# The first graph of a four-layer graph network: its queries taken in halves, two guard scores moved ahead of the values, one mask tile moved to ScalarE

### What is the reference?

```python
x = _layernorm(x + _L0_gnn_ref(x, adj, L0_gnn_Wq, L0_gnn_bq, L0_gnn_Wk, L0_gnn_Wv, L0_gnn_bv), axis=-1)
# _L0_gnn_ref, one head, DH = 128, NEG = -10000.0:
q = hidden_states @ Wq.T + bq
k = hidden_states @ Wk.T
v = hidden_states @ Wv.T + bv
scores = jnp.einsum('bhqd,bhkd->bhqk', q * SCALE, k)
scores = scores + (1.0 - attention_mask)[:, None, :, :] * NEG
probs = jax.nn.softmax(scores, axis=-1)
ctx = jnp.einsum('bhqk,bhkd->bhqd', probs, v)
```

### What does the change do?

The first graph's `q` is evicted from PSUM by ScalarE in two halves of 512 columns, and cast to bf16 by VectorE in two halves: the first after two mask tiles, the second after the first four guards. Guard scores 0 and 1 stand ahead of `v` in the ring and on TensorE; guard scores 0 to 3 need the first half of `qb`, guard score 4 the second. VectorE makes mask tiles 0 to 2 in place of 0 to 3; ScalarE makes tile 3 ahead of `v`'s eviction, tiles 4 to 6 behind it, and tile 7 after the first exponential. The definitions of the three new semaphores are left out below.

```diff
+EARLY_MASKS = 3
...
-            seq += of(0, ("q", 0), ("v", 0)) + of(0, *[("s", t) for t in range(5)])
+            seq += of(0, ("q", 0), ("s", 0), ("s", 1), ("v", 0), ("s", 2), ("s", 3), ("s", 4))
...
-            def make_late_first_maskb():
-                act.wait_ge(maskb_made, T // 2)
-                for t in range(T // 2, T):
+            def make_late_first_maskb(tiles):
+                if tiles[0] == EARLY_MASKS:
+                    act.wait_ge(maskb_made, EARLY_MASKS)
+                for t in tiles:
...
                     if g.base == 0:
                         take_query_weights()
+                        act.wait_ge(first_q_full, 1)
+                        act.activation(qT[:, 0:512], src[:, 0, :], ACT.Identity, bias=bqcol[:, :], scale=SCALE)\
+                            .then_inc(first_q_read, 1)
+                        act.wait_ge(full["q"], 1)
+                        act.activation(qT[:, 512:N], src[:, 1, :], ACT.Identity, bias=bqcol[:, :], scale=SCALE)\
+                            .then_inc(read["q"], 1)
+                        return
...
                 if kind == "first":
-                    for name in ("q", "v"):
-                        take_group(kind, g, name, 0)
-                    make_late_first_maskb()
+                    take_group(kind, g, "q", 0)
+                    make_late_first_maskb([3])
+                    take_group(kind, g, "v", 0)
+                    make_late_first_maskb([4, 5, 6])
...
                         if kind == "first":
+                            if n == 0:
+                                make_late_first_maskb([7])
...
-            def make_early_first_maskb():
-                for t in range(T // 2):
+            def make_early_first_maskb(tiles):
+                for t in tiles:
...
                 if kind == "first":
                     cast_x(g)
-                    make_early_first_maskb()
-                    cast_q(g)
+                    make_early_first_maskb(range(0, 2))
+                    dve.wait_ge(first_q_read, 1)
+                    dve.tensor_copy(qb[:, 0:512], qT[:, 0:512]).then_inc(first_qb_made, 1)
+                    make_early_first_maskb(range(2, EARLY_MASKS))
                 finish = g.base > 1
                 guards(kind, g, range(0, 4))
                 if kind == "first":
+                    dve.wait_ge(read["q"], 1)
+                    dve.tensor_copy(qb[:, 512:N], qT[:, 512:N]).then_inc(qb_made, 1)
                     guards(kind, g, range(4, T))
...
                         last = pe.matmul(s[:, c, :], wqk[:, :], xT[:, c * 512:(c + 1) * 512], start=True, stop=True)
+                        if g.base == 0 and c == 0:
+                            last.then_inc(first_q_full, 1)
...
                 if t == 0:
                     pe.wait_ge(xb_made, g.count(1, 1))
+                    if g.base == 0:
+                        pe.wait_ge(first_qb_made, 1)
+                if t == (T // 2 if g.base == 0 else 0):
                     pe.wait_ge(qb_made, g.count(1, 1))
...
-                    for name in ("q", "v"):
-                        project(kind, g, name)
-                    for t in range(5):
+                    project(kind, g, "q")
+                    guard_scores(kind, g, 0)
+                    guard_scores(kind, g, 1)
+                    project(kind, g, "v")
+                    for t in range(2, 5):
                         guard_scores(kind, g, t)
```

More of the change, by code:

```diff
@@ L268, in gnn_kernel @@
         qb_made = sem("qb_made")
+        first_q_full = sem("first_half_of_first_q_full")
+        first_q_read = sem("first_half_of_first_q_read")
+        first_qb_made = sem("first_half_of_first_qb_made")
         maskb_made = sem("maskb_made")
```

### What does the profiler show before the change?

How to read it: one execution, slowest core, us unless ns; L and a number is a source line. 1 busy time by engine, 2 the same in 40 slices (tenths; PEclk the granted TensorE clock), 3 DMA queues, 4 the chain that set the end, 5 groups by cost and what they waited for, 6 DMA issues and landing times.

```text
span 850.8 us, 25413 instructions
## 1 busy us (share of the span) xinstructions
PE 808.2 (95%) x10860; PEld 672.6 (79%) x10875; DVE 706.7 (83%) x1639; ACT 618.5 (73%) x736; POOL 295.2 (35%) x309
## 2 busy tenths in 40 slices
PE   6988999999999999999999999999999999996895
PEld 3765799867997689867998679976899679983794
DVE  5438887999879897989979898799879989796995
ACT  4755784987769785787768877597758977686862
POOL 0222541336223432326313362144423253225502
PEclk9999999999999999999999999999999999999898
DMA  7953127570469426491474704684154912660110
GB/s 277 180 121 68 55 76 103 100 150 17 117 95 143 107 73 110 68 178 50 125 104 86 164 1 127 102 139 111 50 126 58 193 52 76 96 108 26 51 29 25
DMA packets 167137, 83.70 MB, mean 98 GB/s; under 512 B 136656, under 2 KB 153808, under 8 KB 167024
## 3 DMA queue, kind: packets, MB, share of 16 engines
q1 hardware_dynamic: 159488, 66.87, 38.4%
q0 software_dynamic: 7392, 14.68, 10.0%
q10 hardware_dynamic: 144, 0.52, 0.2%
HBM read 58.85 MB, written 4.33 MB: 74 GB/s over the span
## 4 chain that ended last, share of the span: by engine, by line
PE 85%; DVE 9%; issue 3%; ACT 2%; DMA 0%; POOL 0%; POOLq 0%; DVEq 0%; ACTq 0%
PE ring L1331 22%; PE Z L1295 13%; PE ring L1261 13%; PE Z L1348 13%; PE ring L1308 11%; PE ring L1255 3%; PE ring L1364 3%; DVE ring L815 2%; PE ring L1196 2%; PE ring L1182 2%; ACT qT L655 1%; DVE x L993 1%; DVE cmat L868 1%; PE ring L1220 1%; PE Z L1331 1%
## 5 line engine op out<-in xcount | busy, mean ns | idle before, releaser
L682 ACT ACTIVATE steps<-sjrow,steepsi 128x1024 bf16<-128x1024 f32 x256 | 274.5, 1138 | 92.4 <-DVE cmat L868 70.2
L868 DVE TENSOR_TENSOR cmat<-steps,adj 128x1024 f16<-128x1024 bf16 x184 | 155.9, 892 | 35.8 <-PE ring L1331 21.4
L1295 PEld LDWEIGHTS Z<-vv,probs 128*128 128x128 f32 x1024 | 123.2, 192 | 21.4 <-issue 17.2
L1331 PE MATMUL ring<-vparts,cmat 128*128 128x66 bf16 x4224 | 134.8, 193 | 0.1
L1331 PEld LDWEIGHTS ring<-vparts,cmat 128*128 128x128 f16 x4224 | 133.3, 97 | 0.4 <-issue 0.2
L1261 PE MATMUL ring<-qT,xT 128*128 128x512 f32 x256 | 124.3, 608 | 0.6 <-DVE smax L815 0.6
L1295 PE MATMUL Z<-vv,probs 128*128 128x129 f32 x1024 | 123.4, 275 | 0.0
L504 POOL TENSOR_SCALAR vareps<-meanvar 128x4 f32<-128x4 f32 x64 | 14.7, 229 | 253.6 <-DVE meanvar L889 253.6
L698 ACT ACTIVATE probs<-ring 128x1024 f32<-128x1024 f32 x64 | 65.4, 1022 | 50.8 <-PE ring L1261 43.9
L1308 PE MATMUL ring<-vparts,adj 128*128 128x132 bf16 x1536 | 94.0, 222 | 0.0
L1308 PEld LDWEIGHTS ring<-vparts,adj 128*128 128x128 f16 x1536 | 93.3, 96 | 0.1
(11 more groups left out here) (133 smaller groups left out, 1305.0 us busy)
## 6 DMA issues: line engine op xcount, KB each, us to landing
sjrow<-sj_rows SPq DMA_DIRECT2D x31, 512.0 KB, 4.1
adj<-in_adj_dram POOLq DMA_DIRECT2D x14, 1024.0 KB, 11.1
cmat<-in_adj_dram SPq DMA_DIRECT2D x8, 512.0 KB, 7.7
x<-in_x_dram SPq DMA_DIRECT2D x8, 512.0 KB, 4.2
out_dram<-x SPq DMA_DIRECT2D x16, 256.0 KB, 2.4
xT<-in_xT_dram SPq DMA_DIRECT2D x7, 512.0 KB, 4.8
adjT<-adj SPq DMA_TRANSPOSE x64, 3.5
cmat<-adj SPq DMA_TRANSPOSE x56, 4.3
```

The costliest lines, as they stand in the source:

```text
L682: act.activation(steps[:, n % STEPS, :], sjrow[:, h % 2, :], ACT.Relu, bias=steepsi[:, t, h:h + 1], scale=STEEP).then_inc(step_made, 1)
L868: dve.tensor_tensor(c_of[:, t, :], steps[:, n % STEPS, :], adjs[o.parity][:, t, :], ALU.min)\
L1295: last = pe.matmul(zq[:, q, 0:D + 1], probs[:, n % 2, j, q * P:(q + 1) * P], vv[:, kt, :], start=kt == 0 and q % 2 == 0, stop=kt == T - 1, ...
L1331: last = pe.matmul(s[:, jt, 0:VW], c_of[:, t, jt * P:(jt + 1) * P], vparts[:, t, h, part, :], start=t == 0 and part == 0, stop=t == T - 1 ...
```

### How long did it take before?

| | |
|---|---|
| median of 3 runs | 854.04 us |
| the profiled execution: time | 852.56 us |
| the profiled execution: span | 850.8 us |
| TensorE matmul busy | 808.2 us (95%) |
| VectorE busy | 706.7 us (83%) |
| ScalarE busy | 618.5 us (73%) |
| GpSimd busy | 295.2 us (35%) |
| chain that ended last | PE 85%, DVE 9%, issue 3%, ACT 2% |
| mean granted TensorE clock | 0.989 of full |

### Faster or slower?

The kernel needs nearly the same time, 0.34% more.

The changed kernel takes 857.32 us (median of 16 runs, 854.73 to 860.06) against 854.4 us of the kernel before (16 runs, 853.3 to 856.1): ratio 1.0034, 95% interval 1.0024 to 1.0044, so 2.9 us slower (2.1 to 3.8). The profiled execution took 856.81 us, its span is 855.0 us. The profiled execution of before, at 852.56 us, is 1.8 us under its own median, so the two spans say 4.2 us where the medians say 2.9; what the change does is read from the first 30 us of the traces. Three single executions, of 1029, 2168 and 2952 us, are left out of all that follows; the first is a profiled one of the kernel with TensorE's gap filled, and its mean granted clock was 0.75.

A forecast was written before the change was run, and what follows sets the result against it. The prediction took TensorE to bound the kernel, with 85% of the chain, and summed a serial loss of 0.45 us and a clock loss of 1.7 us to 2.2 us slower: 856.2 us, range 854.2 to 857.4.

The forecast's parts named there:

- the front sets the end: TensorE runs without a pause from st 1's masks at 20.81 us through the first graph's scores, so any shift carries on.
- The gain in front: The first four subtractions on VectorE end near 17.6 us, 2.0 us sooner, with guard score 0 starting at 9.97 us.
- The serial run: On TensorE, guard score 4, st 0's product and masks and guard score 5 take 3.25 us serially: 0.45 us lost.
- The clock: TensorE idles from about 13.8 to 18.0 us, then 3.4 us pass at 1.2 GHz: a loss of 1.7 us.
- ScalarE's extra mask tiles: The mask tile moved to ScalarE and tile 7 behind the first exponential cost only ScalarE time that it has.
- The sum: Whole kernel: 0.45 + 1.7 = 2.2 us slower, 856.2 us; chance 0.62 for slower by over 0.2%.
- The strongest way to the other side: Clock stays up over TensorE's gap, front a few tenths shorter: 854.3 us, no change; chance 0.32 for within 0.2%.

### Why was the prediction right, and which terms were off?

The main cause of the loss is the place of one cast. Guard score 4 needs the second half of the bf16 queries, VectorE casts that half only behind the first four guards, and guard score 4 stands ahead of st 0, the first tile of real scores, in TensorE's order. With the cast moved forward to behind the first row maximum, and everything else of the change kept, the kernel took 853.09 us, 0.9979 of before (0.9970 to 0.9988); with the late cast alone put into the kernel before, it took 857.81 us, 1.0039 (1.0024 to 1.0054), against 1.0034 (1.0024 to 1.0044) for the whole change.

**That the front sets the end** held. The prediction said that TensorE runs without a pause from the masks of st 1 on, so that whatever delays them delays the end. In the first trace st 1's product came 3.77 us later than before, and the second graph's first product, 58 us further on, 3.49 us later; in a second trace of the changed kernel it was 2.82 and 2.89 us.

**The gain in front** was put at 2.0 us and was 1.2 us, as the first four guards ended at 18.38 against 19.56 us (17.94 us, a gain of 1.6 us, in the second trace). The prediction let guard score 0 start where v started before, 9.97 us. It left out that guard score 0 needs more than a free TensorE: the first half of q has to be multiplied, moved out of PSUM by ScalarE and cast by VectorE first. In the first trace that cast ended at 10.32 us (9.89 + 0.43), and the weights of guard score 0 were loaded from 10.44 us. In the second trace the first half of q was multiplied by 8.97 us (7.25 + 1.72), the eviction took 0.69 us and the cast 0.44 us, and TensorE stood idle for 0.34 us until guard score 0 started at 10.36 us. In the first trace q's four matmuls took longer as well, 3.41 us against 2.81 us in the profile before, and ran to 10.77 us. The third row maximum, behind v and guard score 2, started at 14.21 us and not at 13.4; from there to the end of the first four guards it took 4.17 us, as forecast (4.16).

**The serial run** was the right mechanism, at 3.25 us for guard score 4, st 0's product and masks and guard score 5. With 15 idle products put into TensorE's wait, which hold the clock up and change nothing else, these pieces took 3.20 us. But guard score 4 started at 18.55 us where the prediction had 18.0. So st 1's masks came 0.94 us later than before (21.75 against 20.81 us), where the prediction had 0.45, and st 1's product 0.77 us later. The difference is the smaller gain of the step above.

**The clock** was the right mechanism, mis-sized. The prediction took 3.4 us at 1.2 GHz and a loss of 1.7 us from the fall that the kernel before shows near 70 us, behind an idle time of 2.5 us. Three traces have the long gap: two of the changed kernel and one of the kernel before with the late cast alone. In them the clock was at half for 6.8 us each (17.58 to 24.38, 16.04 to 22.88, 16.56 to 23.40 us). It began to fall 1.8 to 3.0 us after TensorE's last guard score, and TensorE was back at work for the last 5.5, 4.5 and 3.5 us of it. In the two traces of the changed kernel the pieces from guard score 4 to guard score 5 took 5.89 and 5.38 us, against 3.20 us with the gap filled: a loss of 2.7 and 2.2 us. The term that was mis-sized is the time of work at half speed: it isn't a fixed 3.4 us, and depends on where the fall comes relative to the program. The medians of whole runs give 1.4 us (0.6 to 2.2) between the gap filled (855.91 us, 23 runs) and not (857.32 us, 25 runs). So the half clock costs time in the whole kernel too; why less of it shows there than in the front isn't settled.

The Trainium skill, "TensorE: Matmul & The Clock Gate", section "HAM oscillation — how this bites in real kernels", describes this pattern for a loop that waits for transfers: a wait on TensorE lets the gate close, and the next burst starts at half rate. The traces agree, with the wait on a cast by VectorE in place of a transfer: st 0's product took 3.41 us behind 4.14 and 4.29 us of idling, and 1.72 us with the gap filled.

**ScalarE's extra mask tiles** were said to cost nothing. The kernel with the cast moved forward keeps them and is 1.4 us faster than before, so they don't outweigh the rest. They weren't tried alone, and that they cost nothing isn't shown.

**The sum** of 2.2 us (856.2 us) stands against 2.9 us measured (857.32 us, inside the range of 854.2 to 857.4, by 0.1 us). Both the gain in front and the cost of the clock were taken too favourably: the terms gave 2.2 us for the front, where the two traces show 3.8 and 2.8 us. That the time still fell inside the range is in part luck. Of the distance between 856.2 and 857.32 us, 0.4 us is the baseline, 854.04 us over 3 runs and 854.4 us over 16. The strongest way to the other side, a clock that stays up over the gap, was seen in no trace without the idle products. Had it stayed up, the front says 0.8 us slower, not 0.3.

### What carries over to other kernels?

When a cast or a load is split so that a first half can be used sooner, look for the first consumer of the second half in its engine's own order, and at what stands behind it there; an in-order engine holds back work that is ready. Place the second half by that consumer. And count for the first half the whole way to its consumer, here an eviction of 0.69 us and a cast of 0.44 us. In this kernel 0.42 us of VectorE, moved from behind the fourth guard to behind the first row maximum, was the difference between 0.34% slower and 0.21% faster. And a wait of several microseconds on TensorE can cost more than its length. Behind 4.1 to 5.1 us of idling the next 3.5 to 5.5 us of work ran at half clock in all three traces, so the first pieces behind such a gap are to be priced at double.

### What did the runs show of the hardware?

- The stretch of granted clock at half lasted 6.8 us in all three traces with a gap of 4.1 to 5.1 us. Falls behind 2.3 to 2.6 us of idling lasted 3.4 us (in the kernel before a mean of 0.66 over 5 us, which is 3.4 us at half). Work went on at full load during the last 3.5 to 5.5 us of the long ones, and at their end the clock rose.
- Whether a fall comes behind the same gap varies. Near 70 us of each trace TensorE waits for the second graph's queries. Behind 2.28 us of idling the changed kernel, in its first trace, stayed at 1.00 from 70 to 80 us. Behind 2.29 us it fell in its second trace (0.75 from 75 to 80 us), as the kernel with the gap filled did (0.66 from 70 to 75 us). Behind 2.51 us the kernel before fell to 0.5 near 71 us.
- The granted clock reads 1.00 over the first 12 us in all six traces used here. Yet q's four matmuls, from about 7 us, took 3.41 us in the first trace of the changed kernel, as much as st 0's product did at a granted 0.50, where 1.77 us is what such a product takes at a granted 1.00. In the front, go by the durations.
